# Token stage of a five-stage model: slots two and three tiles ahead, norm applied on ScalarE, gamma folded into w2, fp32r embedding, final norms begun in the last layer

**Profiler page.** One profiled execution on the slowest core, in us unless ns is written; L12 is line 12 of the kernel. 1 busy time (PEld: TensorE's weight loads), 2 busy tenths in 40 slices (PEclk: granted clock), 3 DMA queues, 4 the chain that ended last, 5 costly groups with the idle time before them and its releaser, 6 DMA issues. The chain is left out here.

```text
span 3567.2 us, 42354 instructions
## 1 busy us (share of the span) xinstructions
PE 3063.6 (86%) x11903; PEld 1700.7 (48%) x11903; DVE 2313.6 (65%) x3887; ACT 1732.1 (49%) x3029; POOL 1925.1 (54%) x1462
## 2 busy tenths in 40 slices
PE   8688887379888888888679999799999969999999
PEld 3344443123333333333246555455555647777777
DVE  1788887489999999999822522244444437666665
ACT  1455554256657557557325444344444425555554
POOL 1788886278988988988720000022222225555554
PEclk9899998589999899899979999899999989999999
DMA  1000000111111111111013221000000025454452
GB/s 30 1 10 5 9 4 0 73 48 72 60 60 72 59 59 71 59 59 71 24 49 73 48 47 24 24 11 7 9 6 6 7 65 118 114 115 108 106 123 71
DMA packets 66626, 176.20 MB, mean 49 GB/s; under 512 B 6632, under 2 KB 11368, under 8 KB 57920
## 3 DMA queue, kind: packets, MB, share of 16 engines
q1 hardware_dynamic: 66496, 174.65, 18.1%
HBM read 170.83 MB, written 3.80 MB: 49 GB/s over the span
## 5 line engine op out<-in xcount | busy, mean ns | idle before, releaser
L795 POOL TENSOR_TENSOR hc<-hs,Cs 128x1024 f32<-128x1024 f32 x256 | 623.8, 2443 | 142.8 <-DVE hs L1169 135.3
L904 PE MATMUL PY<-hc,ident 128*128 128x512 f32 x1024 | 548.2, 661 | 136.3 <-POOL hc L795 102.9
L1169 DVE TENSOR_TENSOR_SCAN hs<-dA,dbx 128x1024 f32<-128x1024 f32 x256 | 585.3, 2286 | 33.1 <-ACT dA L1060 10.0
L1060 ACT ACTIVATE dA<-dl,negA 128x510 f32<-128x510 f32 x512 | 336.9, 711 | 336.0 <-DVE hs L1169 235.6
L2284 POOL TENSOR_TENSOR x_sw<-x_s,x_W 128x512 f32<-128x512 f32 x256 | 331.0, 1294 | 300.5 <-ACT x_s L2414 283.6
L904 PEld LDWEIGHTS PY<-hc,ident 128*128 128x128 f32 x1024 | 194.3, 204 | 384.1 <-issue 241.1
L1160 DVE TENSOR_TENSOR dbx<-du,Bb 128x1024 f32<-128x1024 f32 x256 | 314.3, 1228 | 28.1 <-POOL du L762 4.9
L2524 DVE TENSOR_TENSOR x_hl<-xhf,x_hh 128x512 fp32r<-128x512 f32 x272 | 187.7, 690 | 203.4 <-ACT x_hh L2421 203.4
L1815 POOL TENSOR_TENSOR mixn<-mix,ri 128x256 f32<-128x256 f32 x128 | 79.0, 617 | 443.3 <-DVE ri L2086 443.3
L2421 ACT ACTIVATE x_hh<-xhf 128x512 fp32r<-128x512 f32 x272 | 162.4, 597 | 289.3 <-DVE xhf L2518 289.3
L1531 ACT ACTIVATE hb<-ePH,e_b 128x512 f32<-128x512 f32 x256 | 175.6, 688 | 235.7 <-PE ePH L1415 235.0
(11 more groups left out here) (281 smaller groups left out, 6447.2 us busy)
## 6 DMA issues: line engine op xcount, KB each, us to landing
Cs<-state_out_rows SPq DMA_DIRECT2D x64, 1024.0 KB, 4.7
x_W<-gate_rows SPq DMA_DIRECT2D x128, 512.0 KB, 6.5
wb<-token_weights SPq DMA_DIRECT2D x7, 2048.0 KB, 15.3
araw<-in_x_up SPq DMA_DIRECT2D x16, 272.0 KB, 2.7
w<-in_tok_w SPq DMA_DIRECT2D x16, 192.0 KB, 2.5
x_raw<-in_x_w SPq DMA_DIRECT2D x8, 272.0 KB, 7.1
wb<-in_e_w SPq DMA_DIRECT2D x1, 2048.0 KB, 8.0
e_w<-in_e_w SPq DMA_DIRECT2D x1, 2048.0 KB, 14.0
```

The costliest lines, as they stand in the source:

```text
L795: nc.gpsimd.tensor_tensor(hc[buf(u, n)][:, :, :], hs[n % NHS][:, :, :], c_row, ALU.mult).then_inc(s["hc_ready"], 1)
L904: nc.tensor.matmul(PY[c][:, :], ident[:, :], hc[buf(u, n)][:, c, :], start=(n == 0), stop=(n == S - 1)).then_inc(s["y_step"], 1)
L1060: ins = nc.scalar.activation(dst[:, :, lo:lo + L - 1], src[:, :, lo:lo + L - 1], ACT.Exp, scale=negA[:, d, c, n:n + 1])
L1169: nc.vector.tensor_tensor_scan(order(d, flat(hs[n % NHS])), order(d, flat(dA[d][n % NDA])), order(d, flat(dbx)), 0.0, ALU.mult, ALU.add).t ...
```

**Timings so far.**

| what | value |
|---|---|
| time, median of 3 runs | 3574.32 us (3564.75 to 3579.95) |
| profiled execution, its time and its span | 3568.95 us, 3567.2 us |
| mean granted TensorE clock | 0.938 |
| TensorE busy | 3063.6 us (86%) |
| VectorE busy | 2313.6 us (65%) |
| ScalarE busy | 1732.1 us (49%) |
| GpSimd busy | 1925.1 us (54%) |
| end of the token stage in the trace | about 670 us |

**Task.**

```python
def _L0_tok_ref(x, ...):
    h = lax.conv_general_dilated(x, embed_w, window_strides=(1,), padding=[(3, 3)], ...)   # 7 taps, 80 -> 128
    h = _ln(h.transpose(0, 2, 1) + embed_b, norm0_g, norm0_b)
    def block(h, p):                                  # 8 layers
        y = lax.conv_general_dilated(h, kw, ..., padding=[(3, 3)], feature_group_count=DIM)   # 7 taps, depthwise
        y = _ln(y + kb, lg, lb)
        y = jnp.einsum('btd,fd->btf', y, W1) + B1     # 128 -> 384
        y = jax.nn.gelu(y, approximate=False)
        y = jnp.einsum('btf,df->btd', y, W2) + B2     # 384 -> 128
        return (h + gm * y, None)
    h, _ = lax.scan(block, h, ...)
    return _ln(h, final_g, final_b)
...
h = _L0_tok_ref(...)
h = h + _L0_attn_ref(_layernorm(h), ...)
h = h + _L0_ffn_ref(_layernorm(h), ...)
h = h + _L1_attn_ref(_layernorm(h), ...)
h = h + _L1_ffn_ref(_layernorm(h), ...)
```

**Modification.**

- Each engine's layer work is written as one `slot` per tile, with a prologue and an epilogue. In slot V, TensorE turns tile V to tokens, turns tile V-1 back, does the down projection of V-2 and the up projection of V-1; VectorE takes the moments of V, convolves V+2 and adds the residual of V-2 between the halves of that convolution; ScalarE and GpSimd prepare the taps of V+3.
- ScalarE applies the norm, from a negated mean times the deviation that GpSimd forms in two more small operations; it also forms the products of two taps instead of one.
- gamma is multiplied into w2 once a layer on GpSimd, with an added broadcast load of gamma; the scaled copy is gone and VectorE's residual reads PSUM.
- Each of the three up-projection matmuls waits for its own PSUM bank and signals by itself.
- The embedding is three fp32r products of split operands, seven taps each, in two PSUM banks by turns; x comes in four loads, ahead of the weights.
- The two final norms of tile 0 begin in the fourth slot of the last layer, with buffers of their own, on the PSUM bank of the embedding; ScalarE applies them.

New and kept lines of the engines' programs; the lines taken out are the counterparts in the listing above. Left out are declarations, the epilogues and prologues of some engines, and short helpers for loads, turns and copies.

```diff
+        def after(eng, name, n):
+            if not isinstance(n, int) or n > 0:
+                eng.wait_ge(s[name], n)
...
+        def drive(eng, prologue, slot, epilogue):
+            prologue()
+            def layer(l, par):
+                for t in range(TILES):
+                    slot(l, par, t)
+            layer(0, 0)
+            layer(1, 1)
+            with eng.Fori(1, LAYERS // 2 - 1) as lp:
+                for par in range(2):
+                    layer(2 * lp + par, par)
+            layer(LAYERS - 2, 0)
+            layer(LAYERS - 1, 1)
+            epilogue()
...
         @block.gpsimd
         def _(pool):
...
+            def rstd(U, i):
+                pool.wait_ge(s["moments_ready"], U + 1)
+                after(pool, "norm_ready", U - 1)
+                apart(pool)
+                nc.gpsimd.tensor_tensor(ve[i][:, :], mv[i][:, :, 1], eps6[:, :], ALU.add).then_inc(s["var_eps"], 1)
+                nc.gpsimd.tensor_tensor(nm[i][:, :], mv[i][:, :, 0], minus[:, :], ALU.mult).then_inc(s["var_eps"], 1)
+                pool.wait_ge(s["var_eps"], 2 * U + 2)
+                after(pool, "applied", U - 1)
+                apart(pool)
+                nc.gpsimd.tensor_tensor(rs[i][:, :], ve[i][:, :], mhalf[:, :], ALU.pow).then_inc(s["rstd_ready"], 1)
+                pool.wait_ge(s["rstd_ready"], U + 1)
+                nc.gpsimd.tensor_tensor(nmr[i][:, :], nm[i][:, :], rs[i][:, :], ALU.mult).then_inc(s["norm_ready"], 1)
...
+            def side_taps(V, t, l):
                 if t == 0:
+                    pool.wait_ge(s["taps_ready"], l + 1)
+                pool.wait_ge(s["products_ready"], V + 1)
+                after(pool, "conv_done", V - 1)
                 apart(pool)
                 tmp = lambda x: x[:, :].rearrange("p (b t) -> p b t", b=2)
+                nc.gpsimd.tensor_scalar(tmp(p4), HP[:, 2 * t:2 * t + 2, VT:VT + L], wg[:, VT:VT + 1], 0.0,
+                                        ALU.mult, ALU.add)
+                nc.gpsimd.tensor_tensor(p56[:, :], a5[t % 2][:, :], a6[t % 2][:, :], ALU.add).then_inc(s["side_chain"], 1)
+                pool.wait_ge(s["side_chain"], V + 1)
                 apart(pool)
+                nc.gpsimd.tensor_tensor(side[t % 2][:, :], p4[:, :], p56[:, :], ALU.add).then_inc(s["side_ready"], 1)
+            def scale_down(l, par):
+                pool.wait_ge(s[f"layer_weights{par}"], 48 * (l // 2 + 1) if isinstance(l, int) else 24 * (l + 2 - par))
                 apart(pool)
+                nc.gpsimd.tensor_tensor(w2[par][:, :, :], w2[par][:, :, :],
+                                        gam[par][:, :].unsqueeze(1).to_broadcast([P, FC, P]), ALU.mult
+                                        ).then_inc(s["down_scaled"], 1)
...
+            def slot(l, par, t):
+                V = l * TILES + t
+                rstd(V + TILES, t % 2)
+                final = isinstance(l, int) and l == LAYERS - 1
+                if final and V >= FIN:
+                    final_rstd(V - FIN, 0)
+                if not final or t + 3 < TILES:
+                    side_taps(V + 3, (t + 3) % TILES, layer_of(l, t + 3))
+                if t == 6 and not final:
+                    scale_down(l + 1, 1 - par)
+                if final and V > FIN:
+                    final_rstd(V - FIN - 1, 1)
...
         @block.tensor
         def _(pe):
             def embed(t):
+                if t == 0:
+                    pe.wait_ge(s["ew_low"], 1)
+                pe.wait_ge(s["x_low"], t + 1)
+                after(pe, "embed_copied", t - 1)
+                out = PE_BANK[t % 2][:, :].rearrange("p (b t) -> p b t", b=2)
+                i = t % 2
+                for n, (w, x) in enumerate(((ewh, xh[i]), (ewl, xh[i]), (ewh, xl[i]))):
+                    for k in range(TAPS):
+                        mm = nc.tensor.matmul(out, w[:, k, :], x[:, :, k:k + L], start=(n == 0 and k == 0),
+                                              stop=(n == 2 and k == TAPS - 1))
+                mm.then_inc(s["embed_done"], 1)
+            def t1(U, t, src):
+                after(pe, "applied", U - 1)
                 for j in range(SUB):
+                    mm = nc.tensor.transpose(PT[t % 2][:, j, :], src[t % 2][:, j * P:(j + 1) * P], ident[:, :])
+                mm.then_inc(s["to_tokens"], 1)
...
             def hid(V, t, wi):
+                pe.wait_ge(s["y_ready"], V + TILES + 1)
                 for f in range(FC):
+                    after(pe, "gelu_done", FC * (V - 1) + f + 1)
+                    nc.tensor.matmul(PH[:, f, :], w1[wi][:, f * P:(f + 1) * P], y[t % 2][:, :], start=True, stop=True
+                                     ).then_inc(s["hidden_done"], 1)
             def out(V, t, wi):
+                if isinstance(V, int) and V == 0:
+                    pe.wait_ge(s["embed_copied"], TILES)
+                after(pe, "resid_done", V)
                 for f in range(FC):
+                    pe.wait_ge(s["gelu_done"], FC * V + f + 1)
                     mm = nc.tensor.matmul(PO[:, :], w2[wi][:, f, :], g[t % 2][:, f, :],
                                           start=(f == 0), stop=(f == FC - 1))
+                mm.then_inc(s["mlp_done"], 1)
...
+            def prologue():
+                embed(0)
+                for e in range(TILES):
+                    if e + 1 < TILES:
+                        embed(e + 1)
+                    if e == 0:
+                        pe.wait_ge(s["cols_loaded"], 32)
+                    pe.wait_ge(s["embed_copied"], e + 1)
+                    t1(e, e, ce)
+                    if e >= 1:
+                        t2(e - 1, e - 1)
+            def slot(l, par, t):
+                V = l * TILES + t
+                final = isinstance(l, int) and l == LAYERS - 1
+                pe.wait_ge(s["conv_done"], V + 1)
+                t1(V + TILES, t, cv)
+                if final and V - 1 >= FIN + 2:
+                    pe.wait_ge(s["f_stored"], V - 1 - FIN - 2 + 1)
+                t2(V + TILES - 1, (t - 1) % TILES)
+                if final and V >= FIN:
+                    final_turn(V - FIN)
+                if t == 2:
+                    pe.wait_ge(s["down_scaled"], l + 1)
+                if t >= 2 or not isinstance(l, int) or l > 0:
+                    out(V - 2, (t - 2) % TILES, par if t >= 2 else 1 - par)
+                if t == 1:
+                    pe.wait_ge(s[f"layer_weights{par}"], 48 * (l // 2 + 1) if isinstance(l, int) else 24 * (l + 2 - par))
+                if t >= 1 or not isinstance(l, int) or l > 0:
+                    hid(V - 1, (t - 1) % TILES, par if t >= 1 else 1 - par)
+                if final and V >= FIN + 2:
+                    final_back(V - FIN - 2)
...
         @block.scalar
         def _(act):
+            def x_high(t):
+                c = [lo <= t < hi for lo, hi in CHUNKS].index(True)
+                act.wait_ge(s[f"x_loaded{c}"], 16)
+                after(act, "embed_done", t - 1)
+                nc.scalar.activation(xh[t % 2][:, :, :], xin[:, 2 * t:2 * t + 2, :], ACT.Copy).then_inc(s["x_high"], 1)
             def evac_embed(t):
+                act.wait_ge(s["embed_done"], t + 1)
+                after(act, "to_tokens", t - 1)
+                nc.scalar.activation(ce[t % 2][:, :], PE_BANK[t % 2][:, :], ACT.Identity, bias=cols[:, 0:1]
+                                     ).then_inc(s["embed_copied"], 1)
+            def apply(U, i):
+                act.wait_ge(s["norm_ready"], U + 1)
+                after(act, "to_channels", U - 1)
+                apart(act)
+                for j in range(SUB):
+                    ins = nc.scalar.activation(ln[i][:, j, :], PT[i][:, j, :], ACT.Identity,
+                                               bias=nmr[i][:, j:j + 1], scale=rs[i][:, j:j + 1])
+                ins.then_inc(s["applied"], 1)
...
+            def gelu(V, t, l):
+                after(act, "mlp_done", V - 1)
+                for f in range(FC):
+                    act.wait_ge(s["hidden_done"], FC * V + f + 1)
                     apart(act)
                     nc.scalar.activation(g[t % 2][:, f, :], PH[:, f, :], ACT.Gelu,
+                                         bias=b1[:, bass.ds(l, 1), f]).then_inc(s["gelu_done"], 1)
...
+            def products(V, t, l):
                 if isinstance(V, int) and V < TILES:
+                    act.wait_ge(s["y_ready"], t + 1)
                 else:
+                    act.wait_ge(s["resid_done"], V - TILES + 1)
+                after(act, "side_ready", V - 1)
                 apart(act)
+                split = lambda x: x[:, :].rearrange("p (b t) -> p b t", b=2)
+                nc.scalar.activation(split(a6[t % 2]), HP[:, 2 * t:2 * t + 2, 6:6 + L], ACT.Identity,
+                                     bias=lcol[:, 0, bass.ds(l, 1)], scale=dww[:, bass.ds(l, 1), 6])
+                nc.scalar.activation(split(a5[t % 2]), HP[:, 2 * t:2 * t + 2, 5:5 + L], ACT.Identity,
```

(192 more changed lines are left out.)

435 lines of the change are left out of this document (141 added, 294 removed).

**Predicted.** TensorE was taken to bind the embedding and, at 6.6 us a tile, the changed layers. Embedding minus 50, layers minus 45 and final norms minus 25 us sum to minus 120 us: 3,455 us, range 3,420 to 3,495 us.

**After the run.** The kernel now needs 1.4% less time.

The changed kernel takes 3527.07 us (median of 4 runs, 3522.89 to 3534.84) beside 3572.57 us for the kernel before: ratio 0.9862, 95% interval 0.9821 to 0.9903. That is 45.5 us less, against about 120 us forecast, and outside the range of 3,420 to 3,495 us.

A forecast was written before the change was run, and what follows sets the result against it.

The forecast's parts named there:

- The layers: 64 layer tiles: from 7.66 us to 6.95 us each, with norm application and scaled copy off the chain; minus 45 us.
- What sets the layers' pace: Layer tiles: TensorE's work stays and its 6.6 us binds, with 0.35 us of waits, giving 6.95 us a tile.
- The embedding: Token stage: eight tiles at 6.2 us with fp32r, first layer reached at about 60 us instead of 110; minus 50 us.
- The end: Final norms, 64 us alone before, overlap part of the last layer; its last five slots get longer; minus 25 us.
- The route to a slower time: Layers: GpSimd's rstd chain misses the next transposes every tile; 9.6 us a tile, 124 us more, near 3,625 us; slower 0.02.

**Why the prediction was wrong.**

The direction was right; the size was wrong, because two of the three terms of the sum failed. The changed kernel took 3527.07 us against 3572.57 us before, not 3,455 us. The layers gave 42.2 us and the embedding 24.6 us, and the end of the stage took 20.2 us back; of the 73 us missing from the forecast sum of 120 us, 45 us are the end's and 25 us the embedding's.

**The layers (forecast minus 45 us).** The size of this term held, and it is the main cause of the measured gain: 58 slots took 403.0 us instead of 445.2 us, minus 42.2 us. Most of it comes from taking the norm's application off VectorE: with that alone put back, at the end of VectorE's slot, the slots took 435.3 us, 32.3 us more. The scaled copy on ScalarE, put back alone, cost 16.2 us in the same slots. The two effects add up to more than the gain, so they share some waits, and how much the wider distances between the engines give by themselves was not measured.

**What sets the layers' pace.** The prediction said TensorE's 6.6 us a tile would bind. The slot of 6.95 us on average came out as forecast, but GpSimd set it, so the number was right in part by luck. In the changed kernel's timeline its seven operations follow each other for 6.81 us with no wait on another engine; with one of its full-width additions (1.26 us) left out (the convolution then has six taps of seven) the slots fell to 6.46 us and the kernel to 3494.09 us. GpSimd's busy time before was 6.5 us a tile, next to TensorE's 6.6 us, and the change gave it two more small operations and took away one full-width product.

**The embedding (forecast minus 50 us, measured minus 24.6 us).** The sum put 12.15 us of fp32 matmuls on each of eight tiles and 0.23 us on each fp32r matmul. The 12.15 us is a tile at TensorE's lower rate. From the fifth tile on the kernel before took 6.18 us for it, and a tile in full 7.46 us; the changed kernel, at the higher rate, takes 7.47 us, with a wait of 0.5 us for the low half of x in it. This wait comes from another part of the change: ScalarE's application of the norm, which itself waited 2.72 us for GpSimd in one tile, stands ahead of the copy and the next cast, and with the application on VectorE the same fp32r tiles followed each other after 5.79 us. At the start fp32r runs at the lower rate too: seven matmuls take 2.99 us, 0.43 us each, not 0.23 us, and the eighth tile fell back to that rate. With the embedding put back to fp32 alone the kernel took 3525.23 us, no more than with fp32r. What the change does save is elsewhere: the first matmul starts at 7.03 us instead of 11.54 us, and between the turn of the last embedded tile and that of the first convolved one there are 1.8 us (82.54 to 84.30) instead of 17.7 us (92.23 to 109.91), because the first convolutions now run inside the embedding. The prediction saw the 110 us as eight equal tiles in a row and so missed this wait of 16 us, which the timeline of the kernel before showed.

The Trainium skill ("TensorE: Matmul & The Clock Gate", section "What's actually happening") has an idle TensorE start at 1.2 GHz, half of its full rate. The trace agrees by durations, 512 columns in 0.43 us at the start and 0.25 us later (seven such matmuls in 2.99 and 1.75 us). The granted clock does not show it: it reads 1.00 for 11 to 25 us. The same page, section "Seeing it yourself", warns that the clock's trace events have been observed unreliable.

**The end (forecast minus 25 us, measured plus 20.2 us).** This term failed in its sign. The prediction counted the engines' work (VectorE's 50.87 us above all), let part of it overlap with the last layer and allowed for longer slots there. It did not follow the order on TensorE: the turn for the final norm stands ahead of the down projection and waits for ScalarE to apply the final norm of the tile before, which ScalarE does late in its slot, behind the application for the layer. So TensorE waited 13.49 us in one slot with the projections ready behind it, VectorE's residual waited 10.83 us for them, and the slots took 20.2, 22.0 and 19.0 us instead of 6.8. Only that order changed, the stretch fell from 129.6 to 97.3 us and the kernel to 3493.22 us. With the final norms moved behind all layers it took 3496.40 us. So the overlap cost 31 us in the order chosen, and with the turn behind the projections it gains 3 us at most, which is within the scatter. Even then the stretch is only 12 us shorter than the 109.4 us of the kernel before, half of the 25 us forecast.

**The route to a slower time** that was named, GpSimd's chain missing TensorE's next transposes in every slot, did not come: TensorE waits 0.31 us in a slot, by way of ScalarE. It was the right engine to look at, but at a smaller price: without one of its additions the slot was 0.49 us shorter, where the route put 2 us.

**What to carry to other kernels.**

Before a repeated unit is priced from one row, look at its first and its late instances: here 12.15 us and 6.18 us were the same work. When work of a later phase is put into the slots of an earlier one, write down for each engine what stands in its order behind every new wait; here a wait for a late operation of ScalarE's slot, put ahead of the projections that feed the others, turned all five engines into one chain and cost 34 us. And name the second-busiest engine as the bound when it gets the added operations: here leaving out 1.26 us a tile of GpSimd's work shortened the kernel by 33 us, and the fp32r form of the embedding, behind ScalarE's waits, by nothing that shows.

**What the runs showed of the hardware.**

GpSimd's small operations are stretched while VectorE works. The negated mean (128x4) takes 0.19 us in one slot and 0.74 us in another, where it began 0.07 us after an operation of VectorE with two SBUF inputs and ended 0.06 us after it. Over the 58 such operations between 100 and 500 us it is one or the other: in 41 slots it began 0.07 to 0.09 us after such an operation of VectorE and took 0.72 to 0.74 us, and in the other 17 VectorE's next operation began just after it and it took 0.19 or 0.20 us. The changed kernel's timeline:

```profile
400.99 0.75 DVE L554 SCALAR_TENSOR_TENSOR t_cv<-t_HP,t_dww,t_side 128x512 f32<-128x512 f32 x1 [1.07 <-POOL t_side L238]
401.06 0.74 POOL L205 TENSOR_TENSOR t_nm<-t_mv,t_minus 128x4 f32<-128x4 f32 x1
...
407.88 0.19 POOL L205 TENSOR_TENSOR t_nm<-t_mv,t_minus 128x4 f32<-128x4 f32 x1
407.93 0.75 DVE L554 SCALAR_TENSOR_TENSOR t_cv<-t_HP,t_dww,t_side 128x512 f32<-128x512 f32 x1 [1.21 <-POOL t_side L238]
```

The power for the deviation takes 1.44 us in such a slot and 1.01 us at the end of the stage, where VectorE is idle. The Trainium skill ("SBUF — State Buffer", section "SBUF: two separate sides") calls the port pair of the two engines an exclusive lock that an operation of VectorE with two SBUF inputs holds to its end; the trace agrees with it in the 0.74 us beside 0.75 us. So work added to GpSimd costs more than its duration alone, in the layers above all.
